# One product per batch and one sum per 28 tiles for the places of a two-way edge sort

## The diff under test

In `places`, the four fused multiply-and-sum instructions of a batch, each over 98 elements with a bf16 product thrown away, become one multiplication over 4 x 98 elements, whose product is kept in f32 (`crossed`). After seven batches one reduction over 28 x 98 elements writes the 28 columns of `spot`. The function serves both sorts. The semaphore is now set by the multiplication.

```diff
-        junk = front("junk", [P, 28, GROUPS], BF16)
+        crossed = front("crossed", [P, 28, GROUPS])
...
                     if i >= 2:
                         dve.wait_ge(s_moved, BATCHES * n + i - ((1, 3)[j] if j < 2 else 2) + 1)
-                    for k in range(K):
-                        tile = i * K + k
-                        last = dve.tensor_tensor_reduce(out=junk[:, j * K + k, :], in0=member[:, tile, :],
-                                                        in1=ps[:, 4 + j % 2, k * GROUPS:(k + 1) * GROUPS], scale=1.0, scalar=0.0,
-                                                        op0=ALU.mult, op1=ALU.add, accum_out=spot[:, tile:tile + 1])
-                    last.then_inc(s_spot, 1)
+                    dve.tensor_tensor(crossed[:, j * K:j * K + K, :], member[:, i * K:i * K + K, :], bank_rows(4 + j % 2), ALU.mult)\
+                       .then_inc(s_spot, 1)
                     if j == CHUNKS - 1:
                         c = slice(i * K + K - 28, i * K + K)
+                        dve.drain()
+                        dve.reduce_sum(spot[:, c], crossed[:, :, :], axis=AX_X)
                         dve.drain()
```

## What the kernel has to compute

```python
x = _layernorm(x + _L0_gnn_ref(x, edge_index, edge_weight, ...))           # two rounds of weighted segment_sum over dst
x = _layernorm(x + _L1_gnn_ref(x, edge_index, ...))                        # segment_sum of x[dst] over src
x = _layernorm(x + _L2_gnn_ref(x, edge_attr_128, edge_index, 50000, ...))  # segment_sum of edge_attr over dst
x = _layernorm(x + _L3_gnn_ref(edge_index, edge_type_1001, x, ...))        # two rounds of reflected x[src] over dst

msg = x[src] * ew[:, None]
agg = jax.ops.segment_sum(msg, dst, num_segments=n)
```

## Where the time went without the edit

| | |
|---|---|
| median of 3 runs | 4790.23 us (4780.0 to 4793.05) |
| the profiled execution's own time | 4790.1 us |
| its span | 4788.3 us |
| busy share: TensorE, VectorE, ScalarE, GpSimd | 78%, 71%, 46%, 62% |
| first and last start of the sums of places (both sorts) | 50.8 and 462.0 us |
| first and last start of the scatter by `dst` | 57.8 and 337.2 us |
| VectorE's last work of the preamble before the first edge stage | about 536 us |

### Its profile

One profiled execution on the slowest core, in us unless ns is written; L12 is line 12 of the kernel. 1 busy time (PEld: TensorE's weight loads), 2 busy tenths in 40 slices (PEclk: granted clock), 3 DMA queues, 4 the chain that ended last, 5 costly groups with the idle time before them and its releaser, 6 DMA issues.

```text
span 4788.3 us, 90087 instructions
## 1 busy us (share of the span) xinstructions
PE 3733.1 (78%) x18662; PEld 2287.0 (48%) x18662; DVE 3413.8 (71%) x13249; ACT 2212.5 (46%) x4608; POOL 2964.4 (62%) x3411
## 2 busy tenths in 40 slices
PE   3055799989778999777799999995678774778776
PEld 1012344477523455423598988895224442234443
DVE  5148965355665577854498988897877888777888
ACT  0000036733214688633366666664146562256666
POOL 4650364366566699866566666664665776666787
PEclk6566899999888999898999999997899997899998
DMA  3340156767524788534555555552357773467775
GB/s 89 97 75 6 48 172 219 258 210 235 182 83 146 246 265 265 183 124 131 167 165 160 171 161 160 160 173 69 116 176 232 234 236 116 146 192 251 228 236 193
DMA packets 536159, 810.98 MB, mean 169 GB/s; under 512 B 129245, under 2 KB 184005, under 8 KB 535709
## 3 DMA queue, kind: packets, MB, share of 16 engines
q1 hardware_dynamic: 318844, 532.13, 35.0%
q10 hardware_dynamic: 162769, 169.41, 10.5%
q0 software_dynamic: 54096, 104.47, 7.9%
HBM read 493.49 MB, written 311.41 MB: 168 GB/s over the span
## 4 chain that ended last, share of the span: by engine, by line
PE 49%; DVE 19%; issue 15%; DVEq 6%; POOL 6%; DMA 2%; another core or an unknown queue 1%; ACT 1%; POOLq 0%; ACTq 0%; SPq 0%; PEldq 0%
PE ps L1554 19%; DVEq L68 5%; DVE stat L1122 4%; PE ps L1719 4%; PE ps L1700 4%; PE ps L1701 4%; DVE hit L1071 3%; PE ps L1487 3%; PE ps L1679 2%; POOL got L719 2%; PE ps L1710 2%; PE ps L1680 2%; DVE mv L1128 2%; POOL x2T L734 2%; POOL rstd L754 1%
## 5 line engine op out<-in xcount | busy, mean ns | idle before, releaser
L754 POOL TENSOR_TENSOR rstd<-vare,neg_half 128x4 f32<-128x4 f32 x686 | 710.8, 1036 | 425.1 <-DVE vare L1135 424.1
L1554 PE MATMUL ps<-hit,got 128*128 128x512 bf16 x1172 | 491.9, 420 | 378.8 <-issue 164.5
L1316 ACT ACTIVATE evac<-ps 128x512 f32<-128x512 f32 x392 | 233.5, 596 | 855.2 <-PE ps L1554 617.7
L719 POOL DMA_INDIRECT got<-nodes_l,sorted_by_dst x392 | 397.9, 1015 | 243.2 <-issue 112.4
L1554 PE MATMUL ps<-hit,rest 128*128 128x512 bf16 x1172 | 491.7, 420 | 22.9 <-issue 21.4
L1554 PE MATMUL ps<-hit,tail 128*128 128x512 bf16 x1172 | 490.9, 419 | 15.8 <-issue 14.1
L1163 DVE TENSOR_TENSOR nT<-sums,ps 128x512 f32<-128x512 f32 x392 | 268.7, 686 | 270.7 <-PE ps L1599 120.0
L1301 ACT ACTIVATE ps<-zeros 128x512 f32<-128x512 f32 x588 | 344.3, 598 | 203.2 <-DVEq L428 178.1
L719 POOL DMA_INDIRECT got_pair<-in_x,sorted_by_dst x196 | 205.3, 1047 | 368.9 <-DVEq L428 198.1
L1554 PEld LDWEIGHTS ps<-hit,got 128*128 x1172 | 122.0, 104 | 648.2 <-issue 566.0
L669 POOL DMA_INDIRECT records_by_src<-record,place_src x196 | 201.5, 1028 | 163.2 <-PE ps L1587 89.9
(11 more groups left out here) (276 smaller groups left out, 10310.4 us busy)
## 6 DMA issues: line engine op xcount, KB each, us to landing
nodes_l<-xout SPq DMA_DIRECT2D x196, 256.0 KB
xin<-nodes_l SPq DMA_DIRECT2D x196, 256.0 KB
sums<-sums_l SPq DMA_DIRECT2D x196, 256.0 KB
sums_l0a<-evac_pair ACTq DMA_DIRECT2D x98, 256.0 KB
sums_l<-evac_pair ACTq DMA_DIRECT2D x98, 256.0 KB
sums<-sums_l0a SPq DMA_DIRECT2D x98, 256.0 KB
sums_l0b<-evac ACTq DMA_DIRECT2D x98, 256.0 KB
sums<-sums_l0b SPq DMA_DIRECT2D x98, 256.0 KB
```

The lines of the kernel that those rows point to most:

```text
L719: pool.indirect_dma_start(out=BUFFERS[name].got[0][:, k % RING, :], out_offset=None, in_=table, in_offset=bass.IndirectOffsetOnAxis(ap=sor ...
L754: pool.tensor_tensor(rstd[:, n, at, :], vare[:, n, at, :], neg_half[:, :], ALU.pow)\
L1316: act.activation(w.evac[h][:, slot, :], ps[:, BANKS * h + g % BANKS, :], ACT.Copy).then_inc(s["out"].sem, 1)
L1554: last = pe.matmul(into, part.rearrange("p a d -> p (a d)"), w.hit[:, i % w.hits, :], start=False, stop=False, skip_group_check=True)
```

## On the chip

The edit hardly moved the run time (+0.23%).

With 34 executions of each kernel on the same chips, the changed kernel took 4790.02 us against 4779.88 us, ratio 1.0023 (95% interval 1.0013 to 1.0033): about 11 us slower. A ratio here can differ from the plain quotient of the two medians by up to 0.1%. The first three executions of the kernel before, whose median of 4790.23 us the prediction started from, were on its slow side. The profiled execution of the changed kernel took 4787.48 us, and its span is 4785.7 us. By spans the changed kernel looks 2.6 us faster, so this pair of profiles cannot by itself say where the 11 us come from.

A forecast was written before the change was run, and what follows sets the result against it. VectorE was taken to set the order of work in the preamble, before about 540 us of 4788 us. 16 us lost in the second sort less 35 us kept in the first gave -19, taken as -16: 4774 us, between 4750 and 4806.

The forecast's parts named there:

- the direction: Whole kernel: faster by over 0.3% chance 0.48, within 0.3% 0.34, slower by over 0.3% 0.18.
- the second sort: Preamble, sort by src: VectorE runs freely; batches save 0.8 us per seven, each sum adds 3.0 us, about 16 us lost.
- the first sort's stalls go with the instructions: Sort by dst under GpSimd's scatter: 392 small instructions span about 165 us, some 85 longer ones should need about 80.
- what of that head start is kept: First sort's counting starts some 85 us earlier, slowed under the scatter; about 35 us kept, ending near 340 instead of 374 us.
- The strongest way to the other side: First sort's stalls follow elapsed time, so it gains nothing and 16 us stay lost: about 4806 us; no separate chance given.

## Looking back

### Why the prediction was wrong

The prediction was 4774 us, between 4750 and 4806 us, and faster; the kernel became 0.23% slower, 4790.0 against 4779.9 us. The absolute time lies in the range, the direction does not hold. The forecast started from 4790.2 us, 10 us above the median of 34 executions, and this hides part of its error in the absolute time.

**The main cause.** Two things made the kernel slower: the second sort lost more than the first sort kept (by some 4 us), and a loop far behind the edit stalled longer because its code had moved (by 6 us). In the second sort VectorE runs freely, and all its time counts: the sum over 2744 f32 elements takes 3.01 us for every seven batches, the seven products save 0.9 us, and a chunk went from 5.83 to 7.93 us, 14 to 15 us in seven chunks. With the new form in the second sort alone, the ends of its first and last chunk lay 48.0 us apart, against 35.0 us before. In the first sort VectorE made its places over 100 us sooner, but the last count behind them only started at 353.0, 368.3 and 358.7 us in three profiles with the new form, against 372.6, 372.6, 370.1 and 365.8 us in four with the old: 10 us kept in the mean. And 6 us more were lost in VectorE's loop of the fourth node stage. The sum is 14 - 10 + 6 = +10 us; measured were +11 us, 6 to 16. The sum rests on single profiles, and that it comes so close is in part luck. Plain executions bear out its terms: with the new form in the second sort alone the kernel was 6 us faster in all, but its fourth node stage was 17.6 us shorter, which leaves +12 us (6 to 19) for the sort; with the new form in the first sort alone it was 25 us faster, which leaves -7 us (-16 to +1).

**Right: the second sort.** The prediction estimated 0.6 us a batch and a sum of 3.0 us, 16 us lost in all. The profile shows 0.58 us, 3.01 us and 14 to 15 us.

**Right in kind: the first sort's stalls go with the instructions.** Before, 392 small instructions spanned some 165 us, with "issue" waits ahead of them. The changed kernel's places and sums had none, and the last place came at 107.6 us instead of 220.3 us. The counts started 131 us earlier, where 85 us were forecast. The profile that the forecast was read from was slow there: the kernel before started its counts at 267.2 us in it, at 213.8 us in a second profile and at 207.5 us in one with empty instructions added, and against these two the new form started 70 and 68 us earlier.

**The step that failed: what of that head start is kept.** The prediction said "under the same scatter it goes at about 0.87 us a tile instead of 0.27 us, so only about 35 us of that is kept". By its own rates the sum is smaller: counts from 182 us on at 0.87 us a tile leave some 15 tiles at 340 us and end near 344 us, 29 us earlier than before. And the rate did not hold. It was an average over 267 to 340 us, with the last 15 us at about 0.6 us a tile; from 150 to 325 us the changed kernel made 123 tiles, 1.42 us each, with TensorE waiting for "issue" in front of its product. So a head start of 131 us bought 78 tiles by 340 us (162 against 84), and each is worth only the 0.27 us that it costs afterwards, 21 us by this sum and 19.6 us as measured. With the new form in the first sort alone a head start of 70 us bought 19 tiles and kept 4 us, and between the two kernels with empty instructions one of 68 us bought 20 tiles and kept 7 us. The scatter itself also moved 3 us later, because its first address waits for the first sum; this was left out. So 10 us were kept, 4 to 20 by single pairs of profiles, not 35. Making the first sort's sum twice, 21 us more work on VectorE, cost about 7 us in plain executions (0 to 15), which shows how little time there counts. Why the rate under the scatter varies so much between executions (0.96 to 1.9 us a tile from the first count to 325 us, in eight profiles) was not found.

**The term that was missing: the code's position.** The edit takes 658 instructions out of VectorE's stream ahead of all its later loops. In the fourth node stage's loop VectorE stalled once per turn of 16 groups before (3.1 to 4.1 us) and after (4.9 to 5.5 us); the stage's products spanned 316.3 us before and 322.3 us after. With 329 instructions taken out instead there was no such stall, and the stage took 300.2 us, whichever of the two sorts was changed. With 183 empty instructions added to the kernel before it took 300.0 us, VectorE's queue for instructions moved 11 packets in 310 us instead of 31, and the kernel became 10 us faster (3 to 17), ratio 0.9979. With 73 added to the changed kernel the stage also took 300.0 us, and its ratio to the kernel before went from 1.0023 to 0.9986. The stall sits right behind the loop's branch: in the changed kernel the next instruction came 4.6 us after it, with two packets of that queue in between, and in the kernel with 183 empty instructions 0.3 us after it, with none. The Trainium skill, page "Runtime: NRT & Kernel Launch", section "Instruction fetch mechanics", says that a taken branch whose target isn't in the sequencer's current window of two pages makes it fetch the target by DMA before it can go on. The packets between branch and next instruction agree with this; what the window holds, the runs do not show. By that rule a loop's cost depends on where it lies, so an edit anywhere ahead of it can change the time, as happened here.

**What is left when the loop lies alike.** The two kernels with empty instructions added, in which the stage took 300.0 us, differ by +0.07%, 3 us, less than those runs can tell from nothing (about 10 us either way). So "slower" in the measured comparison is certain only together with the code's position; the sorts by themselves add up to about +4 us by the profiles.

The strongest way to the other side, that the first sort gains nothing because its stalls follow elapsed time, was not what happened: those stalls did vanish, and the wait moved to the counts.

### What to carry to other kernels

A head start on one engine is worth what the work behind it saves at the end, not its length: if that work is throttled by the same neighbour (here the "issue" waits under a scatter), price each unit brought forward at what it costs once the neighbour is done, and take the throttled rate from a stretch that lies wholly under it. Replacing fused multiply-and-sum instructions by one product and a separate f32 sum can pay only where many small instructions are what holds VectorE back; where VectorE runs freely, compare element passes first (2744 elements of sum took 3.01 us, the saving was 0.9 us). Before believing a difference of a few tenths of a per cent, compare the "issue" waits in loops that the edit doesn't touch, and repeat with empty instructions that put the loops elsewhere.

### What the runs showed of the hardware

A loop of VectorE, with the same instructions in it, took 300.0 to 300.2 us in four kernels and 316.3 to 322.3 us in three others (four profiles). The stall per turn of the loop was 0 in the first four, 3.6 to 3.9 us in the kernel before, about 4.3 us with 658 - 14 instructions fewer and about 5.2 us with 658 fewer. It stayed with the kernel on another chip (317.8 us against 316.3 us).

While GpSimd scatters, VectorE is not the only engine that waits for "issue". From 136 to 340 us in the changed kernel TensorE waited 104.9 us for it ahead of its products for the counts, in 67 waits; from 400 us, with no scatter, the counts of the second sort took 56 us for 196 tiles. What holds the two engines is not shown: VectorE's queue for instructions moved three packets from 136 to 340 us, of about 0.5 us each.

A stall that an engine can afford does not show in the time: in the third node stage VectorE stalled five times in each of two profiles of the kernel before, for 20.4 and 21.4 us in all, and not at all in the changed kernel. From the first to the last of its `w_o` products that stage took 924.5 and 921.8 us with the stalls and 921.3 us without, and between 921.2 and 924.7 us in the five other kernels.
